# Mixture of experts on one core: rows 0 to 11 normalised by GpSimd in the last attention chunk, shared tiles between the turnings, choices by maxima over all rows, four result buffers

## The chip, the core and the metric

The kernel runs on one core of a Trainium2 chip. The core has five engines with queues of their own: TensorE (PE, matrix products into PSUM), VectorE (DVE), ScalarE (ACT), GpSimd (POOL) and SyncE (SP, which here only issues DMAs); they wait for each other through semaphores. The metric is the time on the device in microseconds (us), as the median of several runs. One more execution was recorded by the profiler; the rows below are from it.

## What is computed

Sixteen batches of 128 rows and 128 columns pass through four layers, each added to its input or, in the last, computed from it:

```python
x = x + _L0_xattn_ref(_layernorm(x, axis=-1), ctx_1024, ctx_1024, ...)
x = x + _L0_ffn_ref(_layernorm(x, axis=-1), ...)
x = x + _L1_xattn_ref(_layernorm(x, axis=-1), ctx_1024, ...)
x = x + _L1_ffn_ref(_layernorm(x, axis=-1), ...)
```

The change concerns the last one, a mixture of eight experts with one shared expert. On its input `x` (the normalised rows) it computes:

```python
xn = xf * jax.lax.rsqrt(jnp.mean(xf * xf, axis=-1, keepdims=True) + eps)
logits = xn @ router_w.T
probs = jax.nn.softmax(logits, axis=-1)
topk_p, topk_i = jax.lax.top_k(probs, K)
...
order = jnp.argsort(~sel, axis=1, stable=True)
dispatch = order[:, :capacity]
...
gate = jax.nn.silu(jnp.einsum('ech,ehi->eci', xg, rg))
up = jnp.einsum('ech,ehi->eci', xg, ru)
eout = jnp.einsum('eci,eih->ech', gate * up, rd)
...
shared = jax.nn.silu(x @ sg) * (x @ su) @ sd
return shared + SCALE * routed.reshape(b, s, h)
```

There are 2048 rows, K is 2 and the capacity of an expert 320 rows.

## The kernel before

Every engine's program is written out by hand in blocks, one per layer; an engine passes from one block to the next when all have finished (a barrier). Within a block each engine works strictly in the order of its code, and that order and the semaphores set everything. Rows of `x` stay in SBUF as 16 tiles of 128x128.

**Second attention** (`second_attention`, L1234) runs over eight chunks of two batches. In a chunk VectorE goes through four quarters `w` = 0 to 3 (L1636 to L1678). It takes maxima, scales attended values (L1604, L1608), copies the turned ones (L1613), adds the projection to `x` and takes the statistics of the new rows (L1619, L1622). TensorE turns what L1608 wrote, and projects what L1613 copied (L1439). GpSimd adds a bias to the rows (L1324). In the last chunk VectorE also aggregates the statistics of tiles 0 to 11 (`early`, `EARLY` = 12): aggregates and first guess of the root of the variance at `w` = 2, three Newton steps at `w` = 3. These tiles are final by then, since each pair is finished one chunk later.

**The experts** (`mixture`, L1780) begin with VectorE normalising tiles 0 to 11 into `u` (L2087). TensorE turns four tiles at a time into `psX` (L1955); ScalarE copies the high part into `uT` (L2038), VectorE subtracts it and keeps the low part (L2093), and signals `x_done`. VectorE finishes the statistics of tiles 12 to 15 between these. When all 16 are turned, TensorE computes the logits of all tiles (L1962, L1964), two products a tile. Then the shared expert starts in *sections*. A shared section has two jobs of 256 rows with 8 *tiles* of 128 hidden columns each, numbered `k` = 0 to 15: six products into `psG` and `psU` (L1945 to L1947, high and low parts), Silu by ScalarE (L2054), and the product with `psU` by VectorE (L2239). TensorE may be two tiles ahead: tile `k` waits for VectorE's product `k` - 2. Then 64 products into `psD` (L2014) and two additions to `x` (L2255) end the section. Three such sections run, then four rounds of two experts each (tiles of 320 rows, 24 products into `psD`), then the last shared section, whose results go to `late_part` (L2252, tile `m_late`).

Between the first tiles VectorE does the routing, each step ahead of the product of its tile: `logits_and_top` at `k` = 0, `first_choice` at 1, `second_choice` at 2, `choose` at 3. The choices use `max` and `max_index`, one instruction per tile of rows (16 each). Behind tile 4 (`ROUTER_COUNT`) TensorE multiplies the mask with a triangle and with ones (L1971, L1972) to count; VectorE makes places and slots of it at `k` = 5 and 6 (L2178 to L2201). GpSimd then scatters all rows to DRAM by 32 indirect DMAs (L1923), SyncE loads them back in expert order (L1881), and TensorE turns them (L2028).

An expert's result is scaled by ScalarE from `psD` into `eo` (L2070), and GpSimd adds it to `out` with three indirect DMAs (L1932). `eo` has two buffers, and the adds of an expert wait until those of the one before have landed, as two experts can add to the same row:

```python
                for e in range(E):
                    pool.wait_ge(expert_read, e + 1)
                    at_least(pool, added, 16 * len(SLOT_TILES) * e)
```

Behind the last of them GpSimd adds the two halves of `late_part` by two plain DMAs (L1940), which ends the kernel.

## Time and profile before

| what | us |
|---|---|
| median of 3 runs | 740.61 |
| lowest and highest run | 740.6 and 741.57 |
| the profiled execution, its own time | 741.1 |
| span of its trace | 739.3 |
| TensorE, VectorE, ScalarE, GpSimd busy | 641.6, 464.7, 354.4, 281.0 |

Times in the rows are microseconds from the start of the span, unless marked ns; the profiled execution's own time is 1.8 us longer than its span. A row names the engine, the line of the kernel, the operation and output<-input; in square brackets stands how long the engine was idle ahead of it and who released it. "SPq" or "POOLq" is an engine's queue. The page's chain that ended last is found backwards from the end: at each step to what released it. Matrix products overlap, so their times do not add up; the step from one to the next does. The PEclk figure is the clock that TensorE was granted, 1.00 for 2.4 GHz and 0.50 for 1.2 GHz.

### The profile page before, as it was taken

The numbers are of one execution on the slowest core, as the hardware profiler recorded it, in microseconds if no ns is written. First come the engines' busy times: TensorE is split into PE (matmuls) and PEld (weight loads), VectorE is DVE, ScalarE is ACT, GpSimd is POOL, SyncE is SP. The second block draws the span as 40 slices with busy tenths as digits, with TensorE's granted clock in tenths as the row PEclk, the third lists the DMA queues.
The fourth block names the chain that finished last, engine by engine and source line by source line (L and its number), as shares of the span: only waits on it lengthen the run. The fifth ranks groups of instructions, "written<-read, shape, count | busy, mean of one in ns | idle before, by whom it ended". The sixth has DMA issues, their size and how long they took to land. (4 is left out here: it accounts for less than half of the span.)

```text
span 739.3 us, 15587 instructions
## 1 busy us (share of the span) xinstructions
PE 641.6 (87%) x5538; PEld 534.8 (72%) x5538; DVE 464.7 (63%) x1246; ACT 354.4 (48%) x991; POOL 281.0 (38%) x276
## 2 busy tenths in 40 slices
PE   5698899999999999999679369999967799988995
PEld 5676778878787887888569246666646688887885
DVE  5669777575767658577748468778766733344431
ACT  3365456465656646565644135655532222254431
POOL 3055557343434433334310074434500177015662
PEclk8999999999999999999999679999985699999999
DMA  9210500000000000000027623433310011325311
GB/s 290 66 65 1 96 2 1 7 0 7 0 7 0 7 0 0 0 0 1 1 74 197 178 71 84 109 89 90 83 43 31 8 51 31 77 65 139 51 16 18
DMA packets 54698, 38.02 MB, mean 51 GB/s; under 512 B 4853, under 2 KB 49961, under 8 KB 54652
## 3 DMA queue, kind: packets, MB, share of 16 engines
q1 hardware_dynamic: 46924, 28.67, 14.3%
q0 software_dynamic: 7152, 7.51, 5.4%
q10 hardware_dynamic: 576, 1.25, 0.5%
q8 instruction: 27, 0.44, 0.3%
q14 instruction: 19, 0.16, 0.1%
HBM read 16.56 MB, written 6.38 MB: 31 GB/s over the span
## 5 line engine op out<-in xcount | busy, mean ns | idle before, releaser
L378 POOL TENSOR_TENSOR probs<-probs,rec 128x1024 f32<-128x1024 f32 x64 | 121.2, 1894 | 217.7 <-DVE rec L854 217.7
L464 ACT ACTIVATE probs<-psS,nmx 128x256 f32<-128x256 f32 x256 | 118.2, 481 | 3.4 <-DVE nmx L845 3.3
L2239 DVE TENSOR_TENSOR m_a<-m_s,m_psU 128x256 f32<-128x256 f32 (+1 forms) x96 | 42.2, 443 | 66.0 <-ACT m_s L2054 65.8
L845 DVE TENSOR_REDUCE nmx<-psS 128x4 f32<-128x1024 f32 x64 | 77.6, 1214 | 1.1 <-PE psS L615 1.1
L2054 ACT ACTIVATE m_s<-m_psG 128x256 f32<-128x256 f32 (+1 forms) x96 | 38.3, 402 | 83.0 <-PE m_psU L1947 83.0
L615 PE MATMUL psS<-k,q 64*128 64x256 f32 x512 | 72.3, 402 | 3.4 <-ACT probs L464 3.4
L626 PE MATMUL psT<-ident,probs 128*128 128x128 f32 x512 | 67.3, 275 | 0.0
L474 ACT COPY probs<-psT 128x512 f32<-128x512 f32 x64 | 37.5, 586 | 53.7 <-PE psT L626 51.1
L452 ACT ACTIVATE q<-psM,cols 128x256 f32<-128x256 f32 x64 | 26.9, 471 | 73.6 <-PE psM L551 73.5
L642 PE MATMUL psM<-probs,v 128*64 128x128 f32 x512 | 53.4, 284 | 9.1 <-DVE probs L850 7.0
L1932 POOL DMA_INDIRECT out<-m_eo,m_token x24 | 38.0, 1583 | 57.2 <-ACT m_eo L2070 34.0
L626 PEld LDWEIGHTS psT<-ident,probs 128*128 128x128 f32 x512 | 58.3, 142 | 0.8 <-issue 0.5
L615 PEld LDWEIGHTS psS<-k,q 64*128 64x128 f32 x512 | 44.2, 186 | 16.6 <-issue 11.8
L861 DVE COPY attended<-psM 128x256 f32<-128x256 f32 x64 | 26.9, 421 | 45.3 <-PE psM L642 27.9
L464 ACT ACTIVATION_READ_ACCUMULATOR probs<-psS,nmx 128x1 f32 x256 | 54.5, 213 | 0.0
L642 PEld LDWEIGHTS psM<-probs,v 128*64 128x64 f32 x512 | 29.7, 136 | 29.0 <-issue 28.1
L642 PE MATMUL psM<-probs,mv 128*64 128x128 f32 x512 | 50.6, 273 | 0.0
L1587 DVE TENSOR_REDUCE s_nmx<-s_psS 128x4 f32<-128x512 f32 x64 | 41.1, 684 | 14.1 <-PE s_psS L1377 14.1
L1526 ACT ACTIVATE s_pT<-s_psE 128x512 f32<-128x512 f32 x64 | 37.5, 598 | 25.1 <-PE s_psE L1400 24.8
L1923 POOL DMA_INDIRECT gathered<-m_u,m_slot x32 | 31.5, 985 | 44.3 <-issue 44.3
L850 DVE COPY probs<-psT 128x512 f32<-128x512 f32 x64 | 43.6, 681 | 2.6 <-PE psT L626 2.6
L1320 POOL DMA_DIRECT2D s_q_blocks<-s_q1T x64 | 37.4, 590 | 4.0 <-DVE s_q1T L1580 3.5
(295 smaller groups left out, 1646.5 us busy)
## 6 DMA issues: line engine op xcount, KB each, us to landing
s_kc<-k1T SPq DMA_DIRECT2D x16, 256.0 KB
s_k_blocks<-k1T SPq DMA_DIRECT2D x64, 48.0 KB
s_q_blocks<-s_q1T POOLq DMA_DIRECT2D x64, 48.0 KB, 2.2
sgu_raw<-in_L_ffn_rg SPq DMA_DIRECT2D x8, 256.0 KB, 3.5
sgu_raw<-in_L_ffn_ru SPq DMA_DIRECT2D x8, 256.0 KB, 4.1
rd<-in_L_ffn_rd SPq DMA_DIRECT2D x8, 256.0 KB, 4.9
s_k_blocks<-zeros SPq DMA_DIRECT2D x1, 2048.0 KB, 13.7
s_q_blocks<-zeros SPq DMA_DIRECT2D x1, 2048.0 KB, 9.8
```

Source lines behind the costliest of these rows:

```text
L378: pool.tensor_tensor(part, part, rec[:, unit % 2, :].rearrange("p (h k) -> p h k", k=1).to_broadcast([P, 4, 256]), ALU.mult).then_inc(prob ...
L464: last = act.activation(pr[:, slot, r, i, :], psS[:, unit, r, 256 * i:256 * i + 256], ACT.Exp, bias=nmx[:, unit, h:h + 1], accum_out=total ...
L474: act.copy(pT[:, g % 2, 1, :, :], psT[:, 1, :].rearrange("p (t s) -> p t s", t=4)).then_inc(pT_ready[1], 1)
L615: last = pe.matmul(psS[:, unit, r, 256 * i:256 * i + 256], q[OWN[r], m, b * S:(b + 1) * S], k[OWN[r], m, keys, :], start=i == 0, stop=True ...
L626: last = pe.transpose(psT[:, r, c * P:(c + 1) * P], pr[:, slot, r, i, kt * P:(kt + 1) * P], ident[:])
L642: last = pe.matmul(psM[OWN[part], bank, i * S:(i + 1) * S], values, pT[:, unit, part, 2 * i + kt, :], start=kt == 0, stop=kt == 1)
L845: dve.tensor_reduce(nmx[:, unit, :], psS[:, unit, :, :].rearrange("p r (i k) -> p (r i) k", i=2), AX_X, ALU.max, negate=True).then_inc(max ...
L850: dve.tensor_copy(pT[:, unit, 0, :, :], psT[:, 0, :].rearrange("p (t s) -> p t s", t=4)).then_inc(pT_ready[0], 1)
L1587: dve.tensor_reduce(nmx[:, b, j, :], psS[:, j % 2, :].rearrange("p (t k) -> p t k", t=G), AX_X, ALU.max, negate=True).then_inc(max_ready, 1)
L1932: pool.indirect_dma_start(out_rows, bass.IndirectOffsetOnAxis(ap=token[0:rows, e, c:c + 1], axis=0), eo[0:rows, e % 2, c, :], None, bounds ...
L2054: act.activation(s[:, k % 2, 0:n], psG[:, k % 2, 0:n], ACT.Silu).then_inc(s_ready, 1)
L2239: dve.tensor_tensor(dst, s[:, k % 2, 0:n], psU[:, k % 2, 0:n], ALU.mult).then_inc(a_ready, 1)
```

## The change

1. In the last attention chunk VectorE does the early statistics at `w` = 0 and 1. The roots are those of two values at once, so that the factor of the router's second normalisation (`rms`) comes out of the same steps; two products (`root_of_squares`) finish it. Then GpSimd, behind its biases, normalises tiles 0 to 11 into `u`, which now lies in a part of `k1T`.
2. In the mixture TensorE turns rows 0 to 7, starts shared tile 0, and does the other turnings and the logits (now into the second bank of `psD`) ahead of tiles 1, 2 and 3. ScalarE runs a Silu of one column first, which loads its table. The count comes behind tile 7.
3. The choices are made with reductions over all 16 tiles at once: maximum, equality, and the lowest index by a reduction of a code. The logits are taken at `k` = 3, the choices at 4 and 5.
4. `eo` has four buffers, and ScalarE waits for the adds of four experts earlier.

Its core:

```diff
+    def root_of_squares(self, dst, known=None):
+
+        self.chain.add(self.dve.tensor_tensor(dst, self.y[:, 1, :], self.v[:, 0, :], ALU.mult)).wait()
+        ins = self.dve.tensor_tensor(dst, dst, self.y[:, 0, :], ALU.mult)
+        if known is None:
+            self.chain.add(ins).wait()
+        else:
+            ins.then_inc(known, 1)
...
+                pool.wait_ge(m.early_known, 1)
+                for t in range(EARLY):
+                    ins = pool.tensor_scalar(m.u[:, t, 0:D], m.x[:, t, :], m.mean_var[:, t, 0:1], m.rstd[:, t:t + 1], ALU.subtract, ALU.mult)
+                    if t % 4 == 3:
+                        ins.then_inc(m.u_ready, 1)
...
-                        if c.last and w == 2:
+                        if c.last and w == 0:
                             early.aggregate()
                             early.guess()
-                        if c.last and w == 3:
-                            for _ in range(3):
-                                early.step()
-
-                late, early = RowStatistics(dve, chain, m, 8, B), RowStatistics(dve, chain, m, 0, EARLY)
+                            early.step()
+                        if c.last and w == 1:
+                            early.step()
+                            early.step()
+                            early.root_of_squares(m.rms[:, 0:EARLY], m.early_known)
...
-        eo = sb("m_eo", [P, 2, len(SLOT_TILES), D])
+        eo = sb("m_eo", [P, 4, len(SLOT_TILES), D])
...
-        X_ROUTER, X_UT, X_LOGITS, X_PLACE, X_XGT = 0, 1, 5, 6, 7
-        ROUTER_COUNT = 4
+        X_ROUTER, X_UT, X_PLACE, X_XGT = 0, 1, 5, 6
+        ROUTER_COUNT = 7
...
-                for f in range(4):
+                def turn_inputs(f):
...
-                pe.wait_ge(x_done, X_LOGITS)
-                for t in range(B):
-                    part = slice(t * P, (t + 1) * P)
-
-                    at = t * 2 * E
-                    pe.matmul(psX[:, X_LOGITS % 2, at:at + 2 * E], uT[:, 0, part], rwT[:, :, :].rearrange("p h e -> p (h e)"),
-                              start=True, stop=False)
-                    last = pe.matmul(psX[:, X_LOGITS % 2, at:at + E], uT[:, 1, part], rwT[:, 0, :], start=False, stop=True)
-                last.then_inc(x_full, 1)
+                def logits_of(f):
+                    pe.wait_ge(x_done, X_UT + f + 1)
...
+                turn_inputs(0)
+                turn_inputs(1)
+                pe.wait_ge(x_done, X_UT + 1)
...
+                            if sec.first and k == 1:
+                                turn_inputs(2)
+                                logits_of(0)
+                                logits_of(1)
+                            if sec.first and k == 2:
+                                turn_inputs(3)
+                            if sec.first and k == 3:
+                                logits_of(2)
+                                logits_of(3)
...
+                        if sec.first and b == 1:
+                            pe.wait_ge(logits_read, 1)
...
-                for f in range(4):
-                    hi(X_UT + f, uT[:, 0, f * 512:(f + 1) * 512])
+                hi_of_inputs = lambda f: hi(X_UT + f, uT[:, 0, f * 512:(f + 1) * 512])
+                act.activation(s[:, 0, 0:1], m.cols[:, 0:1], ACT.Silu)
+                hi_of_inputs(0)
+                hi_of_inputs(1)
...
+                            if sec.first and k in (1, 2):
+                                hi_of_inputs(k + 1)
...
-                            at_least(act, added, sec.i * (32 * len(SLOT_TILES)) + (b - 1) * (16 * len(SLOT_TILES)))
+                            at_least(act, added, (sec.i * 2 + b - 3) * (16 * len(SLOT_TILES)))
...
-                late = RowStatistics(dve, chain, m, EARLY, B)
-                normalise_rows(0, EARLY)
+                late = RowStatistics(dve, chain, m, EARLY, B, second=RMS_EPS)
...
+                lo_of_inputs(0)
                 late.aggregate()
+                lo_of_inputs(1)
                 late.guess()
-                lo_of_inputs(0)
-                late.step()
-                lo_of_inputs(1)
-                late.step()
-                late.step()
+                for _ in range(3):
+                    late.step()
                 normalise_rows(EARLY, B)
-                lo_of_inputs(2)
-                lo_of_inputs(3)
...
-                    for t in range(B):
-                        chain.add(dve.max(top[0][:, t, :], logits[:, t, :]))
-                    chain.wait()
...
+                def take_logits():
+                    dve.wait_ge(logits_full, 4)
...
+                def choice(c, values):
+
+                    C(dve.tensor_reduce(best[:, c, :], values, AX_X, ALU.max))
...
+                    C(dve.tensor_tensor(equal, values, spread(best[:, c, :]), ALU.is_equal))
+                    C(dve.scalar_tensor_tensor(equal, equal, float(E), experts, ALU.mult, ALU.subtract))
+                    C(dve.tensor_reduce(code[:], equal, AX_X, ALU.max))
+                    C(dve.tensor_scalar(chosen[:, c, :], code[:], -1.0, float(E), ALU.mult, ALU.add))
+                    C(dve.tensor_tensor(one_hot[:, c], experts, spread(chosen[:, c, :]), ALU.is_equal))
...
-                    for t in range(B):
-                        chain.add(dve.max(top[1][:, t, :], others[:, t, :]))
-                    chain.wait()
-                    for t in range(B):
-                        chain.add(dve.max_index(index[:, t, :], top[1][:, t, :], others[:, t, :]))
-                    chain.add(dve.tensor_tensor(u[:, :, D + 2], top[1][:, :, 0], top[0][:, :, 0], ALU.subtract))
+                    choice(1, others)
+                    dve.tensor_tensor(mask[:, :, :], one_hot[:, 0], one_hot[:, 1], ALU.add).then_inc(mask_ready, 1)
+                    chain.add(dve.tensor_tensor(u[:, :, D + 2], best[:, 1, :], best[:, 0, :], ALU.subtract))
                     chain.add(dve.tensor_copy(u[:, :, D + 1], chosen[:, 0, :]))
                     chain.wait()
...
-                def choose():
-                    one_hot_of(1)
-                    dve.tensor_tensor(mask[:, :, :], one_hot[:, 0], one_hot[:, 1], ALU.add).then_inc(mask_ready, 1)
...
-                            if sec.first and k == 0:
-                                logits_and_top()
-                            if sec.first and k == 1:
+                            if sec.first and k in (1, 2):
+                                lo_of_inputs(k + 1)
+                            if sec.first and k == 3:
+                                take_logits()
+                            if sec.first and k == 4:
                                 first_choice()
-                            if sec.first and k == 2:
+                            if sec.first and k == 5:
                                 second_choice()
-                            if sec.first and k == 3:
-                                choose()
```

What this does to two queues is seen in the order of their instructions. First TensorE at the start of the mixture, before, where `m_u` is `u` and `m_rwT` the router's weights; the turnings, the 32 logit products and the first shared tile:

```order
L1955 MATMUL m_psX<-ident,m_u 128x128 [waits m_u_ready]
L1955 MATMUL m_psX<-ident,m_u 128x128 x3
...
L1955 MATMUL m_psX<-ident,m_u 128x128 [waits m_u_ready,m_x_done]
...
L1962 MATMUL m_psX<-m_rwT,m_uT 128x16 [waits m_x_done]
L1964 MATMUL m_psX<-m_rwT,m_uT 128x8
...
L1945 MATMUL m_psG<-m_uT,sgu 128x256 [waits shared_split]
```

The same place in the change (`k1T` now holds `u`):

```order
L1982 MATMUL m_psX<-ident,k1T 128x128 [waits u_ready,m_x_done]
L1982 MATMUL m_psX<-ident,k1T 128x128 x3
L1972 MATMUL m_psG<-m_uT,sgu 128x256 [waits shared_split,m_x_done]
...
L1982 MATMUL m_psX<-ident,k1T 128x128 [waits u_ready,m_x_done]
L1982 MATMUL m_psX<-ident,k1T 128x128 x3
L1992 MATMUL m_psD<-m_rwT,m_uT 128x16 [waits m_x_done]
L1994 MATMUL m_psD<-m_rwT,m_uT 128x8
```

The first shared tile stands behind two turnings instead of behind four and all logits.

Now VectorE in the last attention chunk, from the last maxima to the copy of the turned values (`s_parts` are the maxima, `s_aT` is the copy). Before:

```order
L1599 TENSOR_TENSOR s_parts<-s_rest,s_parts 128x16 [waits s_chained]
L1604 RECIPROCAL s_rec<-s_psR 128x16 [waits s_rows_full]
L1608 TENSOR_TENSOR s_at<-s_psR,s_rec 128x128 [waits s_chained]
L1613 COPY s_aT<-s_psM 128x256 [waits s_misc_full]
L1619 TENSOR_TENSOR x<-x,s_psM 128x256 [waits s_biased,s_misc_full]
```

In the change:

```order
L1620 TENSOR_TENSOR s_parts<-s_rest,s_parts 128x16 [waits s_chained]
L103 BN_AGGR mean_var<-stats 128x2 x12
L108 TENSOR_SCALAR root_tmp<-mean_var 128x12 [waits s_chained]
L110 TENSOR_SCALAR root_tmp<-mean_var 128x12
...
L1625 RECIPROCAL s_rec<-s_psR 128x16 [waits s_rows_full,s_chained]
L1629 TENSOR_TENSOR s_at<-s_psR,s_rec 128x128 [waits s_chained]
...
L119 TENSOR_TENSOR rms<-roots,root_tmp 128x12 [waits s_chained]
L120 TENSOR_TENSOR rms<-rms,roots 128x12 [waits s_chained]
L1634 COPY s_aT<-s_psM 128x256 [waits s_misc_full]
```

The aggregates and the first step stand ahead of the reciprocal, two more steps and two products ahead of the copy; behind the copy they are gone.

## Rows read from the trace of the kernel before

**Rows 1.** The page's head: the span.

```profile
span 739.3 us, 15587 instructions
```

**Rows 2.** Timeline of GpSimd and VectorE from 660 us: start, duration, engine, line, operation.

```profile
662.50 1.60 POOL L1932 DMA_INDIRECT out<-m_eo,m_token  x1 [34.00 <-ACT m_eo L2070]
...
714.80 1.44 POOL L1932 DMA_INDIRECT out<-m_eo,m_token  x1 [0.30 <-issue]
718.55 1.56 POOL L1932 DMA_INDIRECT out<-m_eo,m_token  x1 [2.31 <-DMA out<-m_eo,m_token]
...
722.28 1.43 POOL L1932 DMA_INDIRECT out<-m_eo,m_token  x1 [0.30 <-issue]
...
732.38 0.42 DVE L2252 COPY m_late<-m_psD 128x256 f32<-128x256 f32 x1 [3.15 <-PE m_psD L2014]
...
733.09 1.21 POOL L1940 DMA_DIRECT2D out<-m_late  x1 [2.01 <-DVE m_late L2252]
```

**Rows 3.** Waits, 645 to 739 us: who waited for whom, total, times, longest.

```profile
ACT m_eo L2070 <- DMA out<-m_eo,m_token: 11.4, 4, 3.9
```

**Rows 4.** The chain that ended last: start, duration, what.

```profile
646.84 1.28 ACT L2077
648.14 0.24 ACT m_share L2077
...
710.33 0.87 ACT m_eo L2070 x3
```

**Rows 5.** Stretches: length, busy PE, PEld, DVE, ACT, POOL; PEclk, DMA share, GB/s.

```profile
548.00:584.00 36.00, 23.14 (x96) 20.32 (x97) 26.09 (x178) 5.91 (x11) 1.84 (x12) 0.50 0.13 37
562.50:573.70 11.20, 11.17 (x50) 10.82 (x50) 6.27 (x57) 1.30 (x3) 0.00 (x0) 0.50 0.01 2
```

**Rows 6.** Timeline of the last attention chunk, VectorE and TensorE.

```profile
537.95 0.29 DVE L1608 TENSOR_TENSOR s_at<-s_psR,s_rec 128x128 f32<-128x128 f32 x1
...
540.93 0.71 PE L1439 MATMUL s_psM<-wo,s_aT 128*128 128x128 f32 x4
...
542.54 0.89 DVE L101 BATCH_NORM_AGGREGATE mean_var<-stats 128x2 f32<-128x6 f32 x12
...
546.43 0.17 DVE L81 SCALAR_TENSOR_TENSOR roots<-root_tmp,roots 128x12 f32<-128x12 f32 x1
546.64 0.26 DVE L1604 RECIPROCAL s_rec<-s_psR 128x16 f32<-128x16 f32 x1
```

**Rows 7.** Timeline of the start of the mixture.

```profile
552.78 1.12 PE L1955 MATMUL m_psX<-ident,m_u 128*128 128x128 f32 x4 [1.70 <-DVE m_u L2087]
...
561.75 1.28 ACT L2054 ACT_TABLE_LOAD   x1
...
562.51 0.38 PE L1962 MATMUL m_psX<-m_rwT,m_uT 128*128 128x16 f32 x1 [1.40 <-DVE m_uT L2093]
...
569.61 0.29 DVE L2132 COPY m_logits<-m_psX 128x128 f32<-128x128 f32 x1 [4.35 <-PE m_psX L1964]
```

**Rows 8.** GpSimd: one timeline row, and two groups (xcount, busy, mean ns).

```profile
550.79 0.20 POOL L1907 MEMSET m_ones<- 128x128 f32 x1 [15.19 <-POOLq L1291]
...
L1324 POOL TENSOR_TENSOR x<-x,bo_bc 128x128 f32 x8 | 3.6, 452 | 24.3 <-PE s_psE L1400 24.3
...
L389 POOL TENSOR_SCALAR k1T<-k1T 128x512 f32<-128x512 f32 x2 | 3.0, 1498 | 0.0
```

**Rows 9.** Timeline of TensorE: counting, and the first shared tiles behind the slots.

```profile
581.26 0.63 PE L1971 MATMUL m_psX<-m_mask,m_tri 128*128 128x128 f32 x2
...
586.93 0.39 PE L1945 MATMUL m_psG<-m_uT,sgu 128*128 128x256 f32 x1 [0.88 <-DVE m_a L2239]
...
588.85 0.39 PE L1945 MATMUL m_psG<-m_uT,sgu 128*128 128x256 f32 x1 [0.21 <-DVE m_a L2239]
```

**Rows 10.** Timeline: load of the gathered rows, and the turning that needs them.

```profile
629.70 2.81 SPq L1881 DMA_DIRECT2D k1T<-gathered  x3
...
645.21 1.16 PE L2028 MATMUL m_psX<-ident,k1T 128*128 128x128 f32 x6
```

More of the change, by code:

```diff
@@ L84, with __init__ @@
 class RowStatistics:
-    def __init__(self, dve, chain, m, a, z, both=False):
+    def __init__(self, dve, chain, m, a, z, both=False, second=None):
+        self.second = LN_EPS if second is None else second
+        both = both or second is not None
         self.dve, self.chain, self.m, self.a, self.z, self.both = dve, chain, m, a, z, both
@@ L107, in guess @@
         if self.both:
-            self.chain.add(self.dve.tensor_scalar(self.v[:, 1, :], variance, 1.0 + LN_EPS, LN_EPS * LN_EPS, ALU.mult, ALU.add))
+            self.chain.add(self.dve.tensor_scalar(self.v[:, 1, :], variance, 1.0 + self.second, LN_EPS * self.second, ALU.mult, ALU.add))
         self.chain.wait()
@@ L1671, in chunk @@
                                 late.step()
-                        if c.last and w == 2:
+                        if c.last and w == 0:
                             early.aggregate()
                             early.guess()
-                        if c.last and w == 3:
-                            for _ in range(3):
-                                early.step()
-                late, early = RowStatistics(dve, chain, m, 8, B), RowStatistics(dve, chain, m, 0, EARLY)
+                            early.step()
[3 more added lines that the diff above has]
+                            early.root_of_squares(m.rms[:, 0:EARLY], m.early_known)
+                late, early = RowStatistics(dve, chain, m, 8, B), RowStatistics(dve, chain, m, 0, EARLY, second=RMS_EPS)
                 chunks(dve, chunk, chain)
@@ L1809, in mixture @@
         place = sb("m_place", [P, 2, B, E])
-        others, top = place[:, 0], [sb("m_top", [P, B, 8]), place[:, 1]]
+        others, equal = place[:, 0], place[:, 1]
         assert E == 8
@@ L2140, in one_hot_of @@
-                def one_hot_of(c):
-                    chain.add(dve.tensor_copy(chosen[:, c, :], index[:, :, 0])).wait()
+                for _ in range(3):
+                    late.step()
+                normalise_rows(EARLY, B)
+                late.root_of_squares(rms[:, EARLY:B])
+                spread = lambda rows: rows.rearrange("p (b e) -> p b e", e=1).to_broadcast([P, B, E])
+                experts = iota[:].rearrange("p (b e) -> p b e", b=1).to_broadcast([P, B, E])
+                def take_logits():
+                    dve.wait_ge(logits_full, 4)
+                    parts = scores_in[:, 0:2 * B * E].rearrange("p (b h e) -> p b h e", h=2, e=E)
+                    C(dve.tensor_copy(logits[:, :, :], parts[:, :, 0, :]))
+                    dve.tensor_tensor(logits[:, :, :], parts[:, :, 1, :], logits[:, :, :], ALU.add).then_inc(logits_read, 1)
+                    dve.wait_ge(logits_read, 1)
+                    C(dve.tensor_tensor(logits[:, :, :], logits[:, :, :], spread(rms[:]), ALU.mult))
@@ L2149, in first_choice @@
-                def first_choice():
-                    for t in range(B):
-                        chain.add(dve.max_index(index[:, t, :], top[0][:, t, :], logits[:, t, :]))
-                    chain.wait()
-                    one_hot_of(0)
-                    C(dve.scalar_tensor_tensor(others[:, :, :], one_hot[:, 0], -3e38, logits[:, :, :], ALU.mult, ALU.add))
-                def second_choice():
-                    for t in range(B):
-                        chain.add(dve.max(top[1][:, t, :], others[:, t, :]))
-                    chain.wait()
-                    for t in range(B):
-                        chain.add(dve.max_index(index[:, t, :], top[1][:, t, :], others[:, t, :]))
-                    chain.add(dve.tensor_tensor(u[:, :, D + 2], top[1][:, :, 0], top[0][:, :, 0], ALU.subtract))
+                    C(dve.tensor_tensor(equal, values, spread(best[:, c, :]), ALU.is_equal))
@@ new lines, in choice @@
+                    C(dve.scalar_tensor_tensor(equal, equal, float(E), experts, ALU.mult, ALU.subtract))
+                    C(dve.tensor_reduce(code[:], equal, AX_X, ALU.max))
+                    C(dve.tensor_scalar(chosen[:, c, :], code[:], -1.0, float(E), ALU.mult, ALU.add))
+                    C(dve.tensor_tensor(one_hot[:, c], experts, spread(chosen[:, c, :]), ALU.is_equal))
+                def first_choice():
+                    choice(0, logits[:, :, :])
+                    C(dve.scalar_tensor_tensor(others, one_hot[:, 0], -3e38, logits[:, :, :], ALU.mult, ALU.add))
```

43 lines of the change are left out of this document (21 added, 22 removed).

## Prediction

> **What bounds the kernel now.** I read the page first. Its span [rows 1] and the chain that ended last put the end in one engine's hands: that chain runs through the expert layer only, the last 190 us. So everything ahead of 536 us is left alone, and the change touches nothing there.
>
> I read the end next, on GpSimd [rows 2]. Each expert's result is added to `out` by three indirect DMAs, and the next expert's may start only when these have landed. Expert 0 starts at 662.50 and expert 7 at 718.55, so a step takes (718.55 - 662.50)/7 = 8.0 us and the queue never rests. ScalarE scales a result into one of two buffers and must wait for the add before last: it stood still for 11.4 us in 4 waits on `m_eo` [rows 3], the last one ending at 710.33 [rows 4]. TensorE and VectorE stand behind ScalarE. Hence the last shared section begins only at 710, its second half reaches `m_late` at 732.38, and the DMA at 733.09 ends the run 6.2 us later. So two things bound the end: when expert 0's add starts, and the 11.4 us that the adds put into the compute, which comes back as a late last section.
>
> Then the turn from attention to experts. From 548 to 584 us TensorE's granted clock is 0.50 [rows 5], which is the 1.2 GHz level. In this stretch VectorE normalises 12 tiles before the first turning at 552.78, the logits of all 16 tiles are one block of 32 products from 562.51 to about 569.4 ahead of the first shared tile [rows 7], and the choices are made of 16-fold small instructions ahead of the VectorE products on which shared tiles 2 to 4 wait.
>
> **The change, part by part.**
>
> *Last chunk, VectorE.* The early statistics move from the third and fourth quarter of the chunk to the first and second, and now do both roots. The first quarter gets 12 aggregates (0.89 us [rows 6]) and seven small operations at the 0.2 us step that such chained ones take (546.43 to 546.64 [rows 6]), together 2.2 us. That starts at 537.3, so the scaling at 537.95 [rows 6] ends at about 540.1 instead of 538.2; TensorE's turning of it slips by 0.65. Then come six steps and two products, 1.6 us, so the copy behind them ends at 542.1 and the projection of 540.93 [rows 6] starts at 542.15: TensorE is 1.2 us late. In return the nine small operations ahead of the last reciprocal at 546.64 [rows 6] are gone; they had held it back 0.9 us. Net: +0.3 us at the end of attention (0 to +1.3).
>
> *Last chunk, GpSimd.* It gets 12 tiles from 541.75 on, and had been idle for 15.19 us [rows 8]. The page's nearest rows: a 128x128 add 0.45 us, a 128x512 tensor-scalar 1.50 us [rows 8]; a quarter of the latter is 0.37, and with a fixed part as large as that of the copies it is 0.52. I take 0.52, since it is the same kind of instruction: 12 x 0.52 = 6.3 us, done at 548.0. The barrier falls at 550.8 with the new order, so the cover is 9.0 us, or 0.75 us a tile; nothing of it is on the path. Beyond 0.75 each 0.1 us a tile costs 1.2 us. I found no VectorE operation beside it that reads two operands from SBUF, so I add nothing for VectorE.
>
> *Start of the expert layer.* I replayed it from 551.1 (550.84 + 0.3) at the slow clock. Four turnings take 1.12 us; the 32 logit products took 6.85, so a product steps by 0.214, six of a tile take 1.28 and the logits of eight tiles 3.4; a 128x128 operation of VectorE takes 0.29 plus 0.04 for its wait [rows 7]. Turnings of rows 0 to 7 run at once, 551.3 to 553.6. ScalarE loads its table meanwhile (1.28 us, at 561.75 before [rows 7]), so its first copy is at 552.7. Tile 0 runs 554.1 to 555.5, the third turning and eight logits to 560.0, tile 1 to 561.3, the last turning and tile 2 to 563.7, the other logits to 567.1, tile 3 to 568.4. VectorE, which does the late roots until 559.2, is ready for tile 1 in time. It takes the logits at 567.2 and needs 1.0 us, the first choice 7 operations or 2.2 us, the second with its mask 2.4 us. Tile 4 ends at 569.7, tile 5 at 571.0, tile 6 starts at 572.0 and tile 7 at 574.85; the counting product starts at 576.2. It was at 581.26 [rows 9]: 5.05 us earlier. The chain behind it (counts, places, slots; 581.26 to the tile at 586.93, 5.7 us) is unchanged, so tile 11 starts at about 582.0. Before, tile 8 stood in this place at 586.93 [rows 9]: three tiles fewer, at 0.955 us each (588.85 - 586.93 for two). Gain: 586.93 - 582.0 + 3 x 0.955 = 7.8 us. It moves the whole of the three shared sections and expert 0's add.
>
> The gathered rows are no new wait: their load was issued at 629.70, its last part at 632.5, lands by 639 at the longest (6.2 us), and the turning that needs it was at 645.21 [rows 10]. Scatter moves by 5.05, sections by 7.8, so 3.5 us are left.
>
> The Trainium skill (ScalarE: Activation LUTs, What ACT_TABLE_LOAD costs) gives a switch of table 1283 ns and then another 1380 ns of drain. By that page the early load would delay ScalarE's first copy to about 554.1, and with it all that follows by 1.4 us: 728.9 instead of 727.5. The trace disagrees: its load at 646.84 takes 1.28 us and the activation behind it starts at 648.14 [rows 4].
>
> *Four result buffers.* The waits of 11.4 us [rows 3] go. What is late next is the queue of adds itself, whose 8.0 us a step stay. Expert 6's last DMA at 714.80 was followed by expert 7's first at 718.55, 3.75 us later [rows 2]. So behind expert 7's last at 722.28 the first late DMA could start at 725.9 (I take 3.6), and the second after its 1.21 and the 0.30 between such issues, at 727.4 against 733.09: 5.7 us less. From it I take 0.3 for two adds that land together. This needs `m_late` by 727.1 instead of 732.8, that is 5.7 of the 11.4 us. TensorE works up to two tiles ahead of ScalarE, which hid a part of each of the four waits (I estimate 0.8 us each, 3.4 in all), so about 8 of the 11.4 come back and the queue decides. Gain 5.4 us. The bounds are 2.3, if only half of the 11.4 comes back and the adds end 3 us later, and 6.0.
>
> Sum: 741.1 (the profiled execution's own time, with 739.3 of span) - 7.8 - 5.4 = 727.9. The median of the runs is 0.5 below that execution, so 727.4, say **727.5**.
>
> **The rivals.**
>
> *The clock comes back early.* The new order keeps TensorE busy from 554 on. At full clock from about 563 the last eight logits (3.4) and tiles 2, 3 and 7 (1.28 each, of which about 3.2 on the path) would take half: 3.3 us less, 724. From about 571 it would be 1 us. Against it: TensorE was busy without a break from 562.51 to 573.7 before, and the clock stayed at 0.50 [rows 5]; it rose at about 585.5, behind tiles that had run without a break from 579.8, and in the new order VectorE's choices still break the row of tiles twice before 574.85. The Trainium skill (TensorE: Matmul & The Clock Gate, What's actually happening) says that the throttled state is the default and activity releases it. By that rule this rival would be the likely one; the trace shows activity that did not release it.
>
> *Compute or dearer adds bound the end.* If less than 5.7 of the 11.4 us comes back, or the adds, now running beside heavier loading, cost 0.4 us more a step, the end loses 2 to 4 us: 729.5 to 731.5. For it: compute stays ahead of the queue by only 2 us. Against: expert weights are loaded at fixed distances from the sections, and these move with expert 0's add.
>
> *GpSimd's tiles are slow.* Pointer scalars may cost more than an immediate. At 1.0 us a tile the barrier moves 3 us: 730.5.
>
> *Slower than before.* The same mechanism at another size: the barrier between attention and experts waits for GpSimd. It eats the whole gain where 12c - 9.0 > 13.2, at c = 1.85 us a tile, five times a quarter of the 128x512 row; at 2.1 us the time would be 743.7.
>
> *The four buffers do nothing.* If ScalarE's waits were a symptom of the adds alone, the last section would still be compute bound at 733 - 7.8: 732.8.
>
> **How the numbers follow.** Forecast 0.60 (726 to 729.5); clock early 0.14 (723.5 to 726); compute or adds 0.13 (729.5 to 732); slow tiles 0.07 (729.5 to 735); buffers idle 0.03; slower 0.03. The range of 724.3 to 731.5 leaves out half of the early clock below (0.06), and above it the two last cases and the dearer part of the two before them (0.12). A measurement of this kernel can tell about 0.2% from no change, 1.5 us. All cases but the last are far beyond it: faster 0.96, same 0.01, slower 0.03.
>
> **What would show it.** GpSimd's 12 tiles between 542 and 548.5 at 0.4 to 0.7 us each; the first shared product at about 554; the counting product at 576.2; the expert layer's sections 7.8 us earlier from there on; expert 0's add near 654.7 and steps of 7 to 10 us without a gap up to expert 7 near 710.8; no wait of ScalarE on `m_eo`; the last two DMAs 1.6 us apart, both behind the adds. Wrong it would be if the barrier moved by more than 1 us, if the clock were up before 574, or if the last DMA waited for `m_late` and not for the queue of adds.

## The result, and the profile after

The changed kernel takes 737.31 us in the median of 7 runs (735.67 to 738.6), the kernel before 741.15 beside it: ratio 0.9943, 95% interval 0.9922 to 0.9963. The forecast was 727.5 with a range of 724.3 to 731.5. The sign was right, the gain was 3.8 us instead of 13. The profiled execution took 735.67, the lowest of the seven, and its span is 5.4 us under that of the kernel before:

```profile
span 733.9 us, 15490 instructions
```

First the turn from attention to experts, where [rows 6, 7, 8] stood: GpSimd's timeline (start, duration, engine, line, operation; idle time ahead and who ended it).

```profile
540.65 9.38 POOL L1367 TENSOR_SCALAR k1T<-x,mean_var,roots 128x128 f32<-128x128 f32 x12 [6.13 <-DVE rms L120]
555.60 0.20 POOL L1934 MEMSET m_ones<- 128x128 f32 x1 [5.58 <-POOLq L1306]
```

The same place on VectorE and TensorE:

```profile
548.90 0.49 DVE L1643 BATCH_NORM_STATS2 stats<-x 128x6 f32<-128x128 f32 x2
...
555.64 0.24 PE L1976 MATMUL m_psX<-ident,router 8*128 8x8 f32 x1 [7.23 <-PEq L1306]
555.81 1.97 PE L1982 MATMUL m_psX<-ident,k1T 128*128 128x128 f32 x8
558.35 0.58 PE L1972 MATMUL m_psG<-m_uT,sgu 128*128 128x256 f32 x1 [0.57 <-DVE m_uT L2144]
```

And on ScalarE, the load of its table, the Silu of one column and the first copy:

```profile
555.60 1.28 ACT L2093 ACT_TABLE_LOAD   x1 [10.81 <-PEq L1306]
556.90 0.20 ACT L2093 ACTIVATE m_s<-cols 128x1 f32<-128x1 f32 x1
557.01 0.57 ACT L2085 CAST m_uT<-m_psX 128x512 fp32r<-128x512 f32 x1
```

The twelve tiles take 0.78 us each and end at 550.03, 0.64 us behind VectorE's last statistics (549.39). But the mixture starts at 555.60. Behind the tiles lie 5.58 us in which no engine has an instruction of work on record; before, the start followed VectorE by 0.29 us.

Then the clock, in stretches of the changed kernel (length, busy PE, PEld, DVE, ACT, POOL; PEclk, DMA share, GB/s), for [rows 5]:

```profile
556.00:565.00 9.00, 8.43 (x39) 8.03 (x39) 6.28 (x29) 3.12 (x6) 1.34 (x6) 0.50 0.52 147
565.00:572.00 7.00, 6.71 (x47) 6.38 (x46) 3.68 (x11) 2.13 (x5) 0.00 (x0) 0.83 0.00 0
...
576.00:580.00 4.00, 3.74 (x17) 3.74 (x18) 2.04 (x11) 0.38 (x1) 0.00 (x0) 0.50 0.00 0
...
645.00:653.00 8.00, 8.00 (x34) 7.07 (x34) 2.75 (x6) 2.60 (x6) 0.00 (x0) 0.57 0.00 0
653.00:660.00 7.00, 7.00 (x57) 6.40 (x55) 3.53 (x5) 3.63 (x7) 0.97 (x1) 1.00 0.23 73
```

The granted clock rises to 1.00 at about 567, falls again with the waits for the choices, and falls once more behind 645, where TensorE runs most of a stretch at half of its clock (0.57 in the mean). Before, in the same stretch, it did not fall:

```profile
645.00:653.00 8.00, 5.66 (x37) 4.71 (x35) 4.10 (x13) 5.10 (x9) 0.00 (x0) 1.00 0.12 35
```

Last the end, in the timeline of TensorE, ScalarE, GpSimd and VectorE, for [rows 2, 10]:

```profile
639.06 1.16 PE L2075 MATMUL m_psX<-ident,k1T 128*128 128x128 f32 x6
...
657.23 0.87 ACT L2121 ACTIVATE m_eo<-m_psD,m_weight 128x128 f32<-128x128 f32 x3 [0.49 <-PE m_psD L2061]
659.03 1.59 POOL L1959 DMA_INDIRECT out<-m_eo,m_token  x1 [34.23 <-ACT m_eo L2121]
...
718.24 1.43 POOL L1959 DMA_INDIRECT out<-m_eo,m_token  x1 [0.30 <-issue]
724.40 1.28 POOL L1967 DMA_DIRECT2D out<-m_late  x1 [4.73 <-DVE m_late L2284]
726.96 0.42 DVE L2284 COPY m_late<-m_psD 128x256 f32<-128x256 f32 x1 [3.15 <-PE m_psD L2061]
727.68 1.20 POOL L1967 DMA_DIRECT2D out<-m_late  x1 [2.00 <-DVE m_late L2284]
```

Both late DMAs wait for `m_late`, not for the adds: the compute still sets the end. The waits of ScalarE ahead of `m_eo` (645 to 739 us: total, times, longest) say why. Before, beside [rows 3]:

```profile
ACT m_eo L2070 <- PE m_psD L2014: 3.6, 4, 2.1
```

After:

```profile
ACT m_eo L2121 <- PE m_psD L2061: 12.3, 8, 2.4
```

The 11.4 us of waits for adds are gone, and 8.7 us of waits for TensorE stand in their place.

**Where the time went.** Executions differ in their early stages, which the change doesn't touch: VectorE's last statistics ended between 548.98 and 553.49 in the traces of this study. So I compare stretches from there on. They are: last statistics to the start of the mixture; start to the turning of gathered rows; turning to expert 0's `m_eo`; that to the second `m_late`. The last column is span minus the last statistics. "Again" is a second profiled execution of the changed kernel (`after_again` below).

| | last statistics | to start | to turning | to expert 0 | to `m_late` | rest of span |
|---|---|---|---|---|---|---|
| before | 550.50 | 0.29 | 94.42 | 15.51 | 71.66 | 188.80 |
| after | 549.39 | 6.21 | 83.46 | 18.17 | 69.73 | 184.51 |
| after, again | 550.92 | 6.70 | 85.63 | 18.16 | 69.71 | 187.18 |
| forecast, as change | +0.3 | 0 | -8.1 | 0 | -5.4 | |
| measured, as change | -1.11 | +5.92 | -10.96 | +2.66 | -1.93 | |

The measured row sums to -5.4, the difference of the spans. The start that comes late (5.9) and the buffers that give little (3.5) are 9.4 us of miss; the clock gives 2.2 in one stretch and takes 2.7 in another. The spans are 5.4 us apart and the medians 3.8: this profiled execution was a quick one, with an attention that ended 1.1 us earlier, which the change does not explain.

### The profile page after: what moved, and what is told of

The parts are those of the page before. It is cut to its first block and busy times, and to the rows that moved or that the text cites. A ratio compares the mean times of both kernels' runs of the same rounds, so it can differ in the third digit from the quotient of the medians.

```text
span 733.9 us, 15490 instructions
## 1 busy us (share of the span) xinstructions
PE 641.3 (87%) x5538; PEld 535.7 (73%) x5538; DVE 455.3 (62%) x1138; ACT 355.1 (48%) x992; POOL 290.1 (40%) x288
## 5 line engine op out<-in xcount | busy, mean ns | idle before, releaser
L1950 POOL DMA_INDIRECT gathered<-k1T,m_slot x32 | 31.3, 979 | 36.1 <-issue 36.1
```

## The experiments

Theory A: GpSimd's queue, arriving late at the end of its block, holds the barrier for 5 to 6 us, whatever it did. Rival B: the tiles are longer than recorded. Theory C: TensorE's own work covered most of ScalarE's waits for adds. `probe`, `late_memset`, `wait_only`, `act_waits`, `eight` and `dve_last_memset` were run once each, with the profiler, so they are read from their traces; the others have 6 or 12 runs.

**probe.** Witnesses in the changed kernel; the memset on GpSimd and the copies on ScalarE.

```diff
+                pool.memset(m.rms[:, EARLY:B], 0.0)
...
+                for i in range(3):
+                    act.wait_ge(m.u_ready, i + 1)
+                    act.copy(xt[:, 0, i:i + 1], m.cols[:, i:i + 1])
```

> The changed kernel with witnesses: ScalarE, idle at the end of the last attention chunk, waits for u_ready 1, 2 and 3 and copies one column after each, and GpSimd sets four columns behind its twelve tiles. In the changed kernel GpSimd's last tile is recorded to end at 550.03 and the mixture starts at 555.60. Theory A, a hand-over of GpSimd at the end of a block: the three copies stand 0.2 to 0.4 us behind the recorded ends of tiles 3, 7 and 11 (about 543.8, 546.9 and 550.1), the memset at about 550.1, and the mixture still starts 5.3 to 5.6 us behind it. Rival B, the tiles are longer than recorded (about 1.25 us each): the copies stand at about 545.7, 550.7 and 555.5, at growing distance behind the recorded ends, and the start follows the last within 0.4 us.

Timeline of GpSimd:

```profile
543.25 9.35 POOL L1367 TENSOR_SCALAR k1T<-x,mean_var,roots 128x128 f32<-128x128 f32 x12 [6.15 <-DVE rms L120]
552.55 0.09 POOL L1370 MEMSET rms<- 128x4 f32 x1
558.20 0.20 POOL L1938 MEMSET m_ones<- 128x128 f32 x1 [5.56 <-POOLq L1306]
```

Timeline of ScalarE:

```profile
547.28 0.20 ACT L1582 CAST s_xt<-cols 128x1 fp32r<-128x1 f32 x1
549.53 0.19 ACT L1582 CAST s_xt<-cols 128x1 fp32r<-128x1 f32 x1 [2.05 <-POOL k1T L1367]
552.63 0.19 ACT L1582 CAST s_xt<-cols 128x1 fp32r<-128x1 f32 x1 [2.91 <-POOL k1T L1367]
```

Eight tiles of 0.779 from 543.25 end at 549.48, twelve at 552.60: the copies that wait for them stand 0.05 and 0.03 us behind (the first was held by ScalarE's own work). The tiles really are done when the record says. B falls; the 5.56 us come behind them.

**late_memset and wait_only.** The kernel before, with an idle GpSimd made to arrive late: it waits for VectorE's last addition, and in `late_memset` sets one column behind it.

```diff
+                end = Chunk(PAIRS - 1, 1, PAIRS // 2 - 1, last=True)
+                pool.wait_ge(misc_done, end.fill("wo'") + 1)
+                pool.memset(shift[:, :, 0:1], 0.0)
```

> The kernel before, with one small memset of GpSimd at the end of the last attention chunk, which waits for VectorE's last addition to x (it ended at 549.98 in the trace of before). No tile is normalised by GpSimd. Theory A: GpSimd's last instruction, whatever it is, delays the start of the mixture by 5.3 to 5.6 us behind its own end: start at about 555.7 instead of 550.8, and the kernel at about 745.5, unless the late start changes the clock. Rival B (only the tiles are long): start at 550.8, the time within 0.5 us of the kernel before.

> The kernel before, where GpSimd only waits for VectorE's last addition to x at the end of the last attention chunk and does nothing behind it. With the small memset behind that wait the mixture started 5.2 us behind VectorE's last statistics instead of 0.29. Theory A1, what costs is an instruction in GpSimd's pipeline that must be finished or written back: start 0.3 us behind the statistics, time within 1 us of the kernel before. Theory A2, what costs is that GpSimd's queue arrives late at the end of its block, whatever it did (its way to the next block takes 5.5 us and is hidden when it arrives early): start 5 us behind the statistics, time about 746.

GpSimd in `late_memset`:

```profile
550.17 0.11 POOL L1351 MEMSET s_shift<- 128x2 bf16 x1 [14.70 <-DVE x L1622]
555.84 0.20 POOL L1910 MEMSET m_ones<- 128x128 f32 x1 [5.56 <-POOLq L1291]
```

GpSimd in `wait_only`, whose last statistics ended at 551.29:

```profile
556.52 0.20 POOL L1909 MEMSET m_ones<- 128x128 f32 x1 [20.12 <-POOLq L1291]
```

746.83 and 748.9 us against medians of 741.93 and 742.35 of the kernel before. The start is 5.20 and 5.23 us behind the last statistics, with a memset of 0.11 us and with no instruction at all. So it is the late arrival that costs (theory A2 of the expectation), not an instruction in GpSimd's pipeline (A1).

**act_waits.** The same wait on ScalarE instead of GpSimd.

> The kernel before, where ScalarE instead of GpSimd waits for VectorE's last addition to x at the end of the last attention chunk. If only GpSimd pays for a late arrival at the end of a block: start 0.3 us behind VectorE's last statistics, and the time within 1 us of the kernel before, its early stages aside. If every engine that arrives late pays: 5.2 us behind, time about 746.

740.25 us; the start stands 0.30 us behind the last statistics. ScalarE may arrive late, and so may VectorE, which is the last one in the kernel before (0.29 us); GpSimd may not.

**eight.** Eight tiles on GpSimd, four on VectorE.

> The changed kernel with tiles 0 to 7 on GpSimd and 8 to 11 on VectorE (three in its longest wait, the last behind the copy and behind GpSimd's eighth tile). GpSimd's last tile then ends 8 x 0.78 = 6.25 us behind its start, about 2.5 us before VectorE's last statistics end. Theory A, a fixed 5.56 us behind GpSimd's last instruction: start 3.1 us later than the last statistics end, so 2.6 to 3.1 us earlier than with all twelve. A rival, a hand-over that is paid in full whenever GpSimd did work of this kind late: start 5.5 us behind the last statistics, as with twelve. Time about 734 to 735 by theory A, if the clock behaves as with the early start, 737 by the rival.

```profile
541.95 6.30 POOL L1367 TENSOR_SCALAR k1T<-x,mean_var,roots 128x128 f32<-128x128 f32 x8 [6.15 <-DVE rms L120]
553.83 0.20 POOL L1943 MEMSET m_ones<- 128x128 f32 x1 [5.58 <-POOLq L1306]
```

The hand-over is 5.58 us again, and the start 3.64 us behind the last statistics (550.19): a fixed time that starts with GpSimd's last tile. I had expected 3.1. The time, 736.27, was over the 734 to 735 of theory A. The start stood 2.57 us less behind the last statistics than in `after`, but start to turning took 85.73 us instead of 83.46, since the clock did not come back early, and the clock fell behind 645 as in `after` (18.30 us from the turning to expert 0). So behind the last statistics the span has 184.3 us left in `eight` and 184.5 in `after`.

```diff
-        with nc.Block() as block:
+        with nc.Block(no_gpsimd_drain=True) as block:
...
+                pool.wait_ge(m.u_ready, EARLY // 4)
```

```profile
541.72 9.35 POOL L1367 TENSOR_SCALAR k1T<-x,mean_var,roots 128x128 f32<-128x128 f32 x12 [6.16 <-DVE rms L120]
551.49 0.20 POOL L1935 MEMSET m_ones<- 128x128 f32 x1 [0.42 <-POOLq L1306]
```

The same twelve tiles, and 0.42 us in place of 5.58. The start is 1.52 us behind the last statistics (549.97); I had expected 0.8 to 1.2. 733.41 us, a little over the expected 731 to 733, ratio 0.9878 (0.9843 to 0.9913). This settles where the 5.2 to 5.6 us come from: the way in which a block ends on GpSimd, which the option replaces. That it is the drain and not the barrier beside it is not shown; these runs don't part the two.

**before_end and dve_last_end.** The same option on the last block, in the kernel before and in the version below.

> The kernel before, with the drain left out at the end of the last block (the mixture), where SyncE waits for the landing of the last two additions anyway. In the kernel before the last DMA is issued at 733.09 and the span ends at 739.3, 6.2 us later, of which the transfer takes 3.2 to 3.4. Theory D: the end stands 5.0 us behind the last issue because of the same drain; without it the transfer decides, and the end is 3.5 to 4.5 us behind the issue: 1.7 to 2.7 us less, ratio 0.997. Rival (the landing and the kernel's epilogue make up the 6.2): no change.

> The version with the twelve tiles in VectorE's waits, with the drain left out at the end of the last block. By theory D both add up: 730.4 - 2.2 = 728.2. By the rival 730.4.

`before_end`, its head and GpSimd's last row:

```profile
span 734.6 us, 15590 instructions
...
730.75 1.21 POOL L1940 DMA_DIRECT2D out<-m_late  x1 [2.00 <-DVE m_late L2252]
```

From the last issue to the end are 3.85 us (4.03 in `dve_last_end`) instead of 6.2. So this way of ending a block had decided the kernel's end too, for 2.2 to 2.4 us. The ratio is 0.9974 (0.995 to 0.9997), 1.9 us. `dve_last_end` took 730.84, ratio 0.9842 (0.9807 to 0.9876), and can't be told from `dve_last`: the 728.2 that I had expected did not come, so the 2.2 us stand in its trace and not in its median. Its profiled execution had the latest attention of all but one and part of the later fall of the clock.

**dve_last.** GpSimd does no tile; VectorE does the twelve in its three waits for TensorE.

```diff
+                early_rows(0, 7)
                 o = normalise_attended(1, B)
                 scale_attended(o, 1, 1)
+                early_rows(7, 8)
                 copy_attended(end.fill("at'"))
+                early_rows(8, EARLY)
                 residual(end.fill("wo'"), PAIRS - 1)
```

> The changed kernel with the twelve tiles on VectorE in the last attention chunk, in its three waits for TensorE (2.36, 0.59 and 1.31 us in the changed kernel's trace): seven ahead of the last reciprocal, one behind the scaling, four behind the copy; GpSimd does none. 12 x 0.31 = 3.7 us against 4.26 of waits. Theory A: the start falls 0.3 us behind VectorE's last statistics, at about 549.9 instead of 555.6, and all that follows moves with it: 731.5 to 732.5, 5 to 6 us under the changed kernel. Rival: the late start had brought the clock back early, so that without it the clock returns later and 2 to 3 us are given back, 734 to 735. Rival B (twelve dear tiles were the only delay) gives the same start, so this run does not tell A from B.

VectorE's timeline:

```profile
545.03 1.88 DVE L1702 TENSOR_SCALAR k1T<-x,mean_var,roots 128x128 f32<-128x128 f32 x7
547.48 0.26 DVE L1619 RECIPROCAL s_rec<-s_psR 128x16 f32<-128x16 f32 x1 [0.57 <-PE s_psR L1440]
...
548.99 1.11 DVE L1702 TENSOR_SCALAR k1T<-x,mean_var,roots 128x128 f32<-128x128 f32 x4
550.39 0.42 DVE L1634 TENSOR_TENSOR x<-x,s_psM 128x256 f32<-128x256 f32 x1 [0.29 <-PE s_psM L1454]
```

730.41 us, ratio 0.9851 (0.9829 to 0.9873), 11 us under the kernel before. A tile costs 0.27 us here, against 0.78 on GpSimd, and VectorE still waits for TensorE behind them. The start is 0.29 us behind the last statistics (551.34), and start to turning is 85.65 us, by these rows of GpSimd and TensorE:

```profile
551.63 0.20 POOL L1937 MEMSET m_ones<- 128x128 f32 x1 [15.19 <-POOLq L1306]
...
637.28 1.16 PE L2078 MATMUL m_psX<-ident,k1T 128*128 128x128 f32 x6
```

The clock did return later than in `after`, as the rival of this expectation had it, and gave back 2.2 us; but the later fall did not come either (15.52 us from the turning to expert 0), so the time is 1 us under theory A's 731.5.

**dve_last_memset.** The same with the late memset of GpSimd.

> The version with the twelve tiles in VectorE's waits, and one small memset of GpSimd behind VectorE's last addition to x. If the hand-over alone separates the changed kernel from that version: start 5.2 us behind the last statistics instead of 0.29; granted clock back at 1.00 about 4 us after the first logits and down again twice (some 18 us and some 90 us behind the start), as in the changed kernel and in the kernel before with the memset; start to the first turning of gathered rows 83.5 instead of 85.65 us, from there to expert 0's result 17 to 18.2 instead of 15.5; in all 5.5 to 6.5 us more, 736 to 737. If the clock pattern came from GpSimd's tiles instead, it stays as in the version without memset: 735.5 with 85.65 and 15.5.

The start is 5.20 us late as expected, start to turning 83.88 (the early clock), but turning to expert 0 took 15.50: the later fall did not come. 733.65 us, 2 to 3 us under what I expected, for that reason.

**four_buffers and dve_last_two.** The buffers alone, in the kernel before, and taken out of `dve_last`.

```diff
-        eo = sb("m_eo", [P, 2, len(SLOT_TILES), D])
+        eo = sb("m_eo", [P, 4, len(SLOT_TILES), D])
```

> The kernel before with four result buffers alone. As forecast (8 of the 11.4 us of ScalarE's waits come back, the queue of adds then decides): 5.4 us less, 735.7. Rival C, read from the changed kernel, where ScalarE's wait for TensorE ahead of m_eo grew from 3.6 to 12.3 us while that for the adds went: most of the waits was time in which TensorE still worked at the product that ScalarE would have waited for next; m_late comes 1.9 us earlier relative to expert 0's result: 739.2, and the last DMA waits for m_late.

> The version with the twelve tiles in VectorE's waits, with two result buffers instead of four. Theory C (TensorE's own work covers most of ScalarE's waits): 1.9 to 2.0 us more from expert 0's result to the last m_late (69.7 becomes 71.7), 732.4 against 730.4, and 9 to 11 us of ScalarE's waits on adds. By the forecast (8 of 11.4 us come back, the end goes by the queue of adds) it would be 5.4 us more, 735.8.

`four_buffers`: 740.69, ratio 0.9984 (0.9967 to 1.0002), not told from no change, and clearly not the 5.4 us of the forecast; expert 0 to `m_late` 69.74 us instead of 71.66. `dve_last_two`: 731.83 against 730.41, with ratios whose intervals overlap; 70.66 instead of 69.68, with these waits:

```profile
ACT m_eo L2124 <- DMA out<-m_eo,m_token: 8.1, 3, 3.1
ACT m_eo L2124 <- PE m_psD L2064: 6.0, 5, 2.4
```

8.1 us of waits for adds cost 0.98 us of path; 11.4 us cost 1.93. C holds, and its 1.9 to 2.0 was too much for this pair. In all ten traces with four buffers and in that of `act_waits`, where the adds happened to land sooner and ScalarE never waited with two, this stretch is 69.7 to 69.8: compute sets it, and an add queue that is late is felt only above that. The other three traces with two buffers have 70.82 (`before_end`, 8.2 us of waits for adds), 70.82 (`late_memset`, 10.5) and 71.24 (`wait_only`, 8.6). So two buffers cost between 0.1 and 1.9 us from one execution to the next, and the trace of the kernel before had the most.

**after_again and dve_last_again.** Both once more, measured side by side.

> The changed kernel once more, beside the version with the twelve tiles in VectorE's waits on the same chip. If the two clock effects belong to the kernel, its trace shows again: the granted clock back at 1.00 some 10 us behind the start (start to first scatter 28.4 us, start to the turning of gathered rows 83.5) and down again some 90 us behind the start (turning to expert 0's result 18.2 us instead of 15.5). If they belong to the single execution, 30.7, 85.7 and 15.5 can stand there. Start 6.2 us behind VectorE's last statistics in either case. Ratio 0.993 to 0.995.

> The version with the twelve tiles in VectorE's waits once more. If the clock belongs to the kernel: start to first scatter 30.7, start to the turning 85.7, turning to expert 0's result 15.5, as in its three relatives. If to the execution, 28.4 or 18.2 can stand there. Start 0.29 us behind the last statistics in either case. Against the changed kernel of the same call 5.9 us less if clock effects cancel out, 6.4 us if the later fall belongs to the changed kernel: 730.5 to 731.5 against 737.

`after_again`, stretches:

```profile
568.00:572.00 4.00, 4.00 (x21) 4.00 (x20) 1.53 (x3) 0.97 (x2) 0.00 (x0) 0.50 0.00 0
...
580.00:584.00 4.00, 3.47 (x16) 3.47 (x17) 2.04 (x10) 0.38 (x1) 0.00 (x0) 0.50 0.00 0
...
652.00:656.00 4.00, 4.00 (x15) 3.55 (x16) 1.70 (x4) 1.28 (x3) 0.00 (x0) 0.50 0.00 0
```

`dve_last_again`, stretches:

```profile
642.00:652.00 10.00, 8.71 (x46) 7.56 (x47) 4.30 (x9) 4.14 (x11) 0.00 (x0) 0.83 0.00 0
```

736.77 and 731.67 us; ratios 0.9929 (0.9905 to 0.9952) and 0.9863 (0.9842 to 0.9884). This time the changed kernel kept the low clock until behind 584 (start to turning 85.63, not 83.46), and `dve_last` had the later fall in part (16.95 us, not 15.52). So neither comes with every execution of a kernel.

A late start may still make both likelier. Of the traces with the change's order of instructions, the clock came back early in four of the six whose mixture started over 1 us behind the last statistics (`after`, `probe`, `no_drain`, `dve_last_memset`: 83.5 to 83.9 us from start to turning) and in none of the four that started at 0.29 or 0.30 (85.6 to 85.7). The later fall came in full only in five of the seven traces that started 3.6 us or more behind, and in none of the other nine. No run sets this apart from chance.

## Why the prediction missed

- **Attention end, +0.3.** From the last operation on the maxima (L1599, now L1620) to the end of the last statistics it is 13.41 us in both traces. The small cost was not there.
- **GpSimd's tiles, 0.52 each.** They cost 0.78, over the 0.75 of cover that I had worked out. They end 0.64 us behind VectorE's last statistics, and with the 0.42 us of `no_drain` behind them instead of 5.58 they would have cost 0.8 of the 5.9 us; the other 5.2 are the end of the block. A quarter of the 128x512 row was no guide; the slow rival's 1.0 bounded it.
- **"The barrier falls at 550.8 with the new order, so the cover is 9.0 us".** This step, with its "nothing of it is on the path", failed most. GpSimd's idle 15.19 us [rows 8] looked like cover, but about 5.3 of them (5.58 - 0.29) were the end of its block, hidden because it had arrived early. What could be hidden was from 540.65 to 549.68 - 5.58 = 544.10, that is 3.45 us or four tiles, where 549.68 is the start by VectorE alone (549.39 + 0.29). Cost: 555.60 - 549.68 = 5.9 us, a term that the sum had at nothing. The rival of slow tiles had the barrier as its place and not this price; the one that ended slower than before needed 1.85 us a tile. With a cover of 3.45 us it would have needed (13.2 + 3.45) / 12 = 1.4.
- **The replay of the mixture at the slow clock, 8.1 us from its start on (7.8 and the 0.3 of the later start).** Sound: `dve_last` measured 94.42 - 85.65 = 8.8. No run parts the shared tiles between the turnings from the new choices, so which of them gave how much is open. Its first shared product came 2.75 us behind the start (replay 3.0), logits 15.3 (16.1), the counting product 24.4 (25.1). `after` had 11.0, since its clock rose at about 567, which was my rival of 0.14, whose price of 3.3 was 2.2. As the repeat shows, the order of instructions alone does not bring it: the same kernel has it in one execution and not in the other.
- **ScalarE's first copy behind its table load.** The load of 1.28 us stood at 555.60, the Silu of one column at 556.90 and the first copy at 557.01, 1.4 us behind the start (the replay had 1.6). No further pause of 1.4 us stands there, so the trace agrees with the row of the kernel before. It does not agree with the drain that the Trainium skill (ScalarE: Activation LUTs, What ACT_TABLE_LOAD costs) adds to the load; the measurement decides.
- **Four buffers, 5.4 us.** The step "about 8 of the 11.4 come back and the queue decides" was wrong in size and so in kind: 1.9 came back, and both late DMAs waited for `m_late`. I had allowed 0.8 us of cover for each of the four waits; it was (11.4 - 1.9) / 4 = 2.4. ScalarE would have waited for TensorE's product anyway, up to 2.4 us ahead of each `m_eo`. The floor of my bounds, 2.3, was still too high, and the rival "compute bounds the end" is what came.
- **Not on the list: the later fall of the clock.** It cost 2.7 us in both traces of the changed kernel, nothing in the one of before. TensorE's pauses ahead of it do not tell why: behind the turning of gathered rows it stood still for 0.52 and 1.83 us in the trace of the kernel before, where the clock held, and just as long in `after`.

All three signs that I had named for being wrong came: the barrier moved by more than 1 us, in `after` the clock was up before 574, and the last DMA waited for `m_late`. Of the chances, faster at 0.96 came true, but all the range rested on two terms that were each too good by over 3 us. A floor of 0 for the buffers and a price of 5 for an engine that arrives last for the first time would have carried the range to 738.

## What to carry to other kernels

Work that is short on VectorE fits into its waits for TensorE: twelve tiles in three waits brought 730.4 and 731.7 us, 5 to 7 us under the change. And a wait's length is no measure of what its removal returns: take from it the wait for the next producer that it hides.

## What the runs showed of the hardware

- GpSimd normalises a 128x128 tile of float32 with two pointer scalars in 0.78 us, VectorE in 0.27. The Trainium skill (GPSIMD Engine Reference, Engine selection) has GpSimd at roughly line rate for one input; with these operands the trace shows nearly three times VectorE's time.
- The kernel's own end goes the same way: 6.2 to 6.6 us from the last issue to the end with the drain, 3.9 to 4.0 without.
- The granted clock at the mixture's start returned at about 567 in one trace of the changed kernel, 12 us behind the start, and behind 584 in the other, over 26 us behind it, under the same instructions and with TensorE busy without a break from 564 to 568 in both; what decides that stays open. The Trainium skill (TensorE: Matmul & The Clock Gate, What's actually happening) says that the point of the transition varies from run to run for the same kernel; the two traces agree.
- The later fall, which cost 2.8 us at most, came in `after`, `after_again`, `probe`, `eight` and `wait_only` (18.0 to 18.3 us from the turning to expert 0), in part in `late_memset`, `dve_last_again` and `dve_last_end` (17.0), and in none of the others (15.5). All five that had it in full started 3.6 us or more behind the last statistics, but `dve_last_memset` started late too (5.2 us) and had none of it: a late start may make it likelier, and that is not settled.
